# GAT layers of a graph network: scaling the gathered rows instead of the one-hot columns

## The diff under test

The one-hots stay as they are; the gathered rows are multiplied by the exponentials instead, into a new buffer `zs`, where each tile has 256 scaled columns and its 4 exponentials beside them. VectorE scales the even tiles in two operations of two tiles each, ScalarE the odd tiles in 16 operations. One 260-column matmul for each tile gives numerators and denominators. GpSimd's buffers are released by the scaling, not by the matmuls. `ex` has one buffer instead of two, so the exponentials of a group wait for the matmuls of the one before.

```diff
-        hots = scratch(G * HEADS * TW)
+        zs = scratch(G * (D + HEADS))
...
-        ex = [scratch(LANES) for u in range(2)]
...
+        by_tile = zs.rearrange("p (k w) -> p k w", k=G)
+        ex = by_tile[:, :, D:D + HEADS]
...
         # ScalarE
+                act.wait_ge(part_summed, v + 1)
                 act.wait_ge(diff_ready, v + 1)
-                nc.scalar.activation(ex[u], diff[u], ACT.Exp).then_inc(ex_ready, 1)
+                nc.scalar.activation(ex, lanes(diff[u]), ACT.Exp).then_inc(ex_ready, 1)
...
-                act.wait_ge(part_summed, v + 4)
                 act.wait_ge(ex_ready, v * 2 + 2)
-                for k in range(G // 2 + 1, G, 2):
+                for k in range(1, G, 2):
                     for h in range(HEADS):
-                        ins = nc.scalar.activation(weighted(k, h), one_hot(r, k), ACT.Copy,
-                                                   scale=ex[u][:, h * (G + 1) + k:h * (G + 1) + k + 1])
-                ins.then_inc(hots_act_ready, 1)
-                act.wait_ge(part_summed, v + 5)
+                        ins = nc.scalar.activation(by_tile[:, k, h * HF:(h + 1) * HF],
+                                                   zg[r][:, k * ZW + h * HF:k * ZW + (h + 1) * HF], ACT.Copy,
+                                                   scale=by_tile[:, k, D + h:D + h + 1])
+                ins.then_inc(zs_act_ready, 1)
+                act.wait_ge(part_summed, v + 2)
...
         # GpSimd
-                for q, released in ((0, half_summed), (1, part_summed)):
-                    pool.wait_ge(released, v + 1).then_inc(pool_go, 1)
+                for q in range(2):
+                    pool.wait_ge(zs_ready, v * 2 + 2).then_inc(pool_go, 1)
+                    if q == 1:
+                        pool.wait_ge(zs_act_ready, v + 1).then_inc(pool_go, 1)
                     for k in range(q, G, 2):
                         nc.gpsimd.indirect_dma_start(
...
         # TensorE, tile_sums
-                pe.wait_ge(hots_ready, v * 2 + (q + 1))
                 if q == 0:
+                    pe.wait_ge(zs_ready, v * 2 + 10)
                     pe.wait_ge(sums_ready, v + 1)
                 else:
-                    pe.wait_ge(hots_act_ready, v + 1)
-                for h in range(HEADS):
-                    for j in range(NB):
-                        k = 2 * j + q
-                        ins = nc.tensor.matmul(ps_part[j * TW:(j + 1) * TW, h * HF:(h + 1) * HF], weighted(k, h),
-                                               zg[r][:, k * ZW + h * HF:k * ZW + (h + 1) * HF],
-                                               start=(q == 0 and h == 0), stop=(q == 1), skip_group_check=True)
+                    pe.wait_ge(zs_act_ready, v + 5)
                 for j in range(NB):
                     k = 2 * j + q
-                    ins = nc.tensor.matmul(ps_part[j * TW:(j + 1) * TW, D:D + HEADS], one_hot(r, k),
-                                           lanes(ex[r % 2])[:, k, :], start=False, stop=(q == 1), skip_group_check=True)
+                    ins = nc.tensor.matmul(ps_part[j * TW:(j + 1) * TW, 0:D + HEADS], one_hot(r, k), by_tile[:, k, :],
+                                           start=(q == 0), stop=(q == 1), skip_group_check=True)
...
         # VectorE
+            def weighted_rows(r, tiles):
+
+                z = zg[r].rearrange("p (k w) -> p k w", k=G)[:, tiles, 0:D].rearrange("p k (h f) -> p k h f", h=HEADS)
+                out = by_tile[:, tiles, 0:D].rearrange("p k (h f) -> p k h f", h=HEADS)
+                weight = ex[:, tiles].rearrange("p k (h o) -> p k h o", o=1)
+                count = len(range(tiles.start, tiles.stop, tiles.step))
+                return V.tensor_tensor(out, z, weight.broadcast_to([P, count, HEADS, HF]), ALU.mult)
...
-                dve.wait_ge(part_summed, v + 4)
-                weighted_one_hots(r, 0)
-                weighted_one_hots(r, 1).then_inc(hots_ready, 1)
+                dve.wait_ge(part_summed, v + 1)
+                weighted_rows(r, slice(0, 3, 2)).then_inc(zs_ready, 1)
+                weighted_rows(r, slice(4, 7, 2)).then_inc(zs_ready, 1)
                 if ahead >= 1:
                     over_tiles(v + 1, 1 - u)
                 scale_first(v - 1, 1 - u, base)
-                weighted_one_hots(r, 0, 1).then_inc(hots_ready, 1)
                 add_window(v - 1, 1 - u, base)
```

More of the change, by code:

```diff
@@ L1294, in gat_stage @@
          er_ready, raw_ready, score_ready, eT_ready, ends_ready, lv_ready, state_ready, ini_ready, init_ready, fwd_ready,
-         max_ready, maxT_ready, diff_ready, ex_ready, hots_ready, hots_act_ready, half_summed, part_summed, sums_ready, scaled,
+         max_ready, maxT_ready, diff_ready, ex_ready, zs_ready, zs_act_ready, part_summed, sums_ready, scaled,
          summed, added) = [
@@ L1299, in gat_stage @@
                              "eT_ready", "ends_ready", "lv_ready", "state_ready", "ini_ready", "init_ready", "fwd_ready",
-                             "max_ready", "maxT_ready", "diff_ready", "ex_ready", "hots_ready", "hots_act_ready",
-                             "half_summed", "part_summed", "sums_ready", "scaled", "summed", "added")]
+                             "max_ready", "maxT_ready", "diff_ready", "ex_ready", "zs_ready", "zs_act_ready",
+                             "part_summed", "sums_ready", "scaled", "summed", "added")]
         block = ctx.enter_context(nc.Block())
@@ L1311, in one_hot @@
             return hot[r][:, at:at + TW]
-        def weighted(k, h):
-            at = (k * HEADS + h) * TW
-            return hots[:, at:at + TW]
+        by_tile = zs.rearrange("p (k w) -> p k w", k=G)
+        ex = by_tile[:, :, D:D + HEADS]
         @block.sync
@@ L1467, in step @@
                             bass.IndirectOffsetOnAxis(ap=idx[r][:, k:k + 1], axis=0)).then_inc(got[r], 16)
-            pool.sem_inc(half_summed, 4)
             all_steps(pool, last_quad, step)
@@ L1587, in _ @@
             pe.sem_inc(sums_ready, 1)
-            pe.sem_inc(part_summed, 4)
+            pe.sem_inc(part_summed, 1)
             pe.sem_inc(hotT_ready, 1)
@@ L1608, in step @@
                     line_up(v + 1)
-                tile_sums(v, r, 0).then_inc(half_summed, 1)
+                tile_sums(v, r, 0)
                 if ahead >= 1:
@@ L1780, in _ @@
             V.memset(node.zero, 0.0)
+            dve.sem_inc(zs_ready, 8)
+            dve.sem_inc(zs_act_ready, 4)
             dve.sem_inc(s_pR, 1)
```

## The computation

```python
def _gat_layer(x, W, al, ar, b, src, dst):          # HEADS = 4, ODIM = 64
    z = (x @ W).reshape(n, HEADS, ODIM)
    el = jnp.sum(z * al, axis=-1)
    er = jnp.sum(z * ar, axis=-1)
    e = leaky_relu(el[src] + er[dst], negative_slope=0.2)
    e_max = segment_max(e, dst, num_segments=n)
    ex = jnp.exp(e - e_max[dst])
    denom = segment_sum(ex, dst, num_segments=n)
    alpha = ex / denom[dst]
    msg = z[src] * alpha[:, :, None]
    out = segment_sum(msg, dst, num_segments=n)
    out = out + x.reshape(n, HEADS, ODIM) + b.reshape(HEADS, ODIM)
    return elu(out).reshape(n, 256)
```

## The kernel as it stood

| what | value |
|---|---|
| time, median of 3 runs | 3572.01 us (3570.28 to 3572.07) |
| the profiled execution | 3564.68 us, span 3562.9 us |
| busy, share of the span | PE 82%, POOL 71%, DVE 67%, PEld 61%, ACT 37% |
| granted TensorE clock, mean | 0.652 of full speed |

### Profiler output for the unedited kernel

The page is one execution under the profiler, slowest core; times in us unless marked ns, Lnnn a source line. Parts: engine busy times, 40 slices in busy tenths (PEclk is TensorE's granted clock), DMA queues, the critical chain, the costliest instruction groups (busy, mean ns, idle before and its releaser), DMA issues. The chain is left out here.

```text
span 3562.9 us, 105041 instructions
## 1 busy us (share of the span) xinstructions
PE 2931.6 (82%) x33900; PEld 2187.1 (61%) x33901; DVE 2373.2 (67%) x7260; ACT 1317.1 (37%) x4738; POOL 2538.0 (71%) x2519
## 2 busy tenths in 40 slices
PE   3688888888888859889889898975888888888886
PEld 2455555555555547767767676754666666666665
DVE  6587787878777736666666666654666666666665
ACT  3633333333333224444444444432333333333332
POOL 3277777777777647777777777746777777777773
PEclk9898898989899855555555555555555555555555
DMA  6744444444444434444444444434444444444443
GB/s 195 222 131 127 132 134 127 129 129 127 127 130 127 120 93 123 126 127 123 124 124 126 124 123 130 124 88 109 124 121 121 122 121 121 125 128 122 122 122 84
DMA packets 259185, 450.20 MB, mean 126 GB/s; under 512 B 83953, under 2 KB 162357, under 8 KB 259007
## 3 DMA queue, kind: packets, MB, share of 16 engines
q0 software_dynamic: 119808, 334.13, 33.9%
q1 hardware_dynamic: 139327, 115.47, 10.7%
HBM read 389.29 MB, written 60.10 MB: 126 GB/s over the span
## 5 line engine op out<-in xcount | busy, mean ns | idle before, releaser
L1465 POOL DMA_INDIRECT nodes<-z_rows,scratch x1664 | 1675.4, 1007 | 610.6 <-issue 484.1
L961 POOL DMA_INDIRECT scratch<-h_rows,scratch x832 | 830.9, 999 | 329.0 <-issue 309.5
L1542 PE MATMUL ge_part<-nodes,scratch 128*32 128x64 f32 x13312 | 444.3, 311 | 30.4 <-DVE scratch L1725 27.1
L1437 ACT COPY scratch<-ge_part 128x260 f32<-128x260 f32 x208 | 78.3, 377 | 959.3 <-PE ge_part L1547 959.3
L1542 PEld LDWEIGHTS ge_part<-nodes,scratch 128*32 128x32 f32 x13312 | 345.6, 166 | 68.3 <-DVE scratch L1725 42.7
L1099 DVE TENSOR_TENSOR nodes<-ce_w,scratch 128x768 f32<-128x768 f32 x416 | 377.1, 948 | 0.0
L1432 ACT ACTIVATE scratch<-scratch 128x32 f32<-128x32 f32 x1664 | 375.4, 309 | 0.1
L1005 PE MATMUL ce_part<-nodes,scratch 128*32 128x128 f32 (+1 forms) x6656 | 313.2, 336 | 71.0 <-DVE nodes L1099 70.8
L985 PE MATMUL ce_w<-fc_sb,scratch 64*128 64x256 f32 x1664 | 273.4, 453 | 97.8 <-ACT scratch L892 97.8
L1725 DVE TENSOR_TENSOR scratch<-scratch 128x256 f32<-128x256 f32 x624 | 242.2, 415 | 145.6 <-ACT ge_fac L1423 102.5
L1005 PEld LDWEIGHTS ce_part<-nodes,scratch 128*32 128x32 f32 x6656 | 200.7, 121 | 179.5 <-DVE nodes L1099 87.8
(11 more groups left out here) (217 smaller groups left out, 5505.0 us busy)
## 6 DMA issues: line engine op xcount, KB each, us to landing
nodes<-z_rows,scratch POOLq DMA_INDIRECT x1664
nodes<-hT SPq DMA_DIRECT2D x56, 256.0 KB
scratch<-x SPq DMA_DIRECT2D x52, 256.0 KB, 3.8
scratch<-h_rows,scratch POOLq DMA_INDIRECT x832
z_rows<-scratch SPq DMA_DIRECT2D x28, 264.0 KB
z_rows<-nodes SPq DMA_DIRECT2D x28, 264.0 KB
nodes<-x_skip SPq DMA_DIRECT2D x28, 256.0 KB, 3.0
x_rows<-nodes SPq DMA_DIRECT2D x28, 256.0 KB
```

Of the source, the lines that this page charges most:

```text
L961: nc.gpsimd.indirect_dma_start(xg[u][:, i * D:(i + 1) * D], None, m.h_rows, bass.IndirectOffsetOnAxis(ap=idx[r][:, k:k + 1], axis=0)).then ...
L1465: nc.gpsimd.indirect_dma_start(zg[r][:, k * ZW:(k + 1) * ZW], None, m.z_rows[layer], bass.IndirectOffsetOnAxis(ap=idx[r][:, k:k + 1], axis ...
L1542: ins = nc.tensor.matmul(ps_part[j * TW:(j + 1) * TW, h * HF:(h + 1) * HF], weighted(k, h), zg[r][:, k * ZW + h * HF:k * ZW + (h + 1) * HF ...
```

## On the chip

New time over old: 1.0052, so slower.

The kernel after takes 3,587.65 us, median of nine runs (3,581.76 to 3,603.91), against 3,572.04 us for the kernel before: about 16 us slower by the medians. The ratio over the runs is 1.0052, 95% interval 1.0036 to 1.0067, that is 13 to 24 us. Its runs lie 22 us apart, those of the kernel before 5 us; what spreads them was not found. Two more executions, the profiled one and one of 3,607.69 us, are not among the nine. The profiled execution took 3,583.21 us, with a span of 3,581.3 us, 18.4 us longer than the span before.

What follows compares the result with a forecast made beforehand. GpSimd's gathers were taken to bound the GAT layers; about 0.2 us a group over 208 groups, about 40 us, plus 5 for the tails, gave 3,615 us, range 3,560 to 3,665.

Steps and rivals of the forecast that it cites:

- the gathers set the pace: In the GAT layers GpSimd's 1,664 gathers set the pace; earlier buffer release and fewer, wider matmuls bring nothing.
- gathers are held by VectorE operations with two SBUF operands: Long gathers begin while VectorE reads two SBUF tiles: 1.96 us at the 128x512 operation, 1.20 inside the scaling pair.
- The scalings' term: VectorE's pair, widened to two 128x512 operations, catches a gather in nearly every group: net about 0.2 us a group.
- the third scaling: VectorE's third 128x256 scaling goes, worth about 0.05 us.
- the sum: Over the GAT layers, net about 0.2 us a group over 208 groups, about 40 us, plus 5 for tails: 3,615 us.
- The tails: Few steps after each layer's last gather see ScalarE's extra scaling work, about 2 us a step, some 5 us in all.
- The way to the other side: Removed scaling shortens VectorE's longest run by 0.4 us, could give back 0.2 us a group: near 3,535 us; faster: chance 0.2.

## Review

### Why the prediction missed

The kernel became about 16 us slower (3,587.65 against 3,572.04 us), where 43 were forecast. The main cause of the slowdown is that VectorE's scaling operations, which read two SBUF operands, hold up more of GpSimd's gathers. A hold is here what a gather takes over its usual 945 ns, put down to the VectorE operation running as it begins; the holds in the scalings, summed over the 1,664 gathers, rose from 16.6 to 57.4 us in the profiled executions. With the weights read from PSUM instead and all else of the change left in, they fell to 0.4 us and the kernel took 3,563.77 us, less than the kernel before.

**That the gathers set the pace held.** Inside a layer no gap between two gathers exceeds 0.31 us, before or after, and the gaps of each layer add up to 253 us in both kernels, so neither the earlier release of the buffers nor TensorE's fewer, wider matmuls had anything to give.

**That gathers are held by VectorE operations with two SBUF operands held.** Gathers that began inside a scaling pair (VectorE's two scalings of a group, one right behind the other) took 1.254 us on the mean in the changed kernel and 0.945 us when the pair, of the same length, took its weights from PSUM. The Trainium skill, "SBUF — State Buffer", section "Who interferes with whom", says that a VectorE instruction with two SBUF inputs contends with a GpSimd instruction that reads SBUF, and one with at most one SBUF input outside the two-port modes does not; these two means agree.

**The scalings' term came out right by luck.** The prediction put the net growth of the holds in the scalings at 0.2 us a group, 40 us over 208 groups, and 40.8 us were measured (16.6 to 57.4). But its own terms, 0.5 to 0.6 us a group in the new pair less about 0.2 in the old one and 0.05 in the third scaling (which the change takes out), give 0.25 to 0.35 us where each group has a gather caught, that is 52 to 73 us. And the pair's two levels were too high: the trace shows 0.04 us a group in the old pair, 0.04 in the third scaling and 0.28 in the new pair. About one gather a group did begin in the new pair (205 in 208 groups), as forecast, but only 150 took over 1.0 us. The pair isn't one unbroken hold: gathers that began 0.2 us into it were held 0.36 us on the mean, to about the seam between its two operations; those 0.4 us in, 0.73 us; the 37 that began 0.6 us in, at the seam, 0.03 us.

**The step that failed is the sum: it let every other hold stay as it was.** "The third 128x256 scaling goes, worth about 0.05 us. Net about 0.2 us a group" counts the scalings alone. But the ELU, one 128x512 operation for every four groups, had held gathers for 48.2 us in the kernel before, the largest item; after the change it held them for 19.3 us. All holds together rose by 10.3 us, not by 40. In layer 0 the next gather began 0.13 to 0.16 us into the ELU before (24 of 25) and about 0.85 us after its start now (24 of 25), when it was over; there the one-hot operations behind it caught most of those gathers instead (4.4 to 26.6 us). In layer 1 the ELU's holds fell little (24.0 to 18.4 us), and it was the one-hots' that fell (22.5 to 6.6 us). With the ELU's second operand moved to PSUM in both kernels, so that no ELU can hold a gather, they took 3,535.29 and 3,565.28 us: the change then costs 30.0 us. So the ELU hid some 11 to 14 us of its price (30.0 less the 18.6 that the ratio of 1.0052 gives, or less the 15.6 between the medians); by an estimate from the intervals of these runs that is uncertain by about 9 us. The one-hots' part in layer 1 is not the ELU's doing: between these two edited kernels their holds there fell as well (21.9 to 6.7 us).

What moved the gathers' starts against the ELU, the removed third scaling or the new order of hand-overs, was not tried. One run speaks against the longer holds of the pair as the only reason: with the weights in PSUM, where the pair held nothing, the ELU's holds were 25.4 us, also well below 48.2.

**The tails were sized right.** Some 5 us were forecast for the steps after each layer's last gather; the profile shows 3.8 and 1.4, and the two kernels with the ELU's operand in PSUM differ by 4.5 and 0.0. The remaining 3.4 us of the longer span lie ahead of the first gather of layer 0, in code that the change doesn't touch and whose time varies by more than that between profiles (1,280.5 to 1,286.0 us).

**The way to the other side** (gathers caught mostly in VectorE's longest unbroken run, so that dropping the third scaling there gives back 0.2 us a group) had its premise right. The third scaling, the ELU and the one-hots stand in that run, and held gathers for about 84 of the 105.5 us before. After the change their holds were about 31 us less (the third scaling's 8.6 gone, ELU and one-hots 75.1 to 52.5), while those of the pair rose by 49. So both ways came about at once: the prediction had set them against each other, and its sum should have added them. Whether dropping the third scaling is what lowered the rest was not tried.

**What lay behind the holds was not seen.** With the scalings' holds gone, layer 0 gained 3 us instead of 17, as GpSimd then waited there for VectorE's scaling to release buffers; with the ELU's holds gone too, it gained 1 us more (1,082.8 to 1,081.7), while layer 1 fell from 1,103.8 to 1,074.5 and 1,068.3 us. So holds are not all that the change can cost: with both operands in PSUM, where neither scalings nor ELU held a gather, the changed kernel took 3,552.14 us, and the kernel before with only the ELU's operand there 3,535.29. How much of this the extra ScalarE operation costs, which writes the weights to PSUM, was not separated.

### What to carry to other kernels

Where GpSimd's gathers set the pace, list which VectorE operations run when a gather begins, and take the second SBUF operand away from the largest: one operand of the ELU moved to PSUM gave 34 us (3,569.19 to 3,535.29) in the unchanged kernel, and needed nothing of this change. A cost that depends on where two engines' operations meet isn't additive: add up all such meetings before and let each of them move, or the term that you can see is counted in full and those that it displaces not at all. And a loop that shows no wait at all can be the next bound as soon as the first is relieved, as in layer 0 here.

### What the runs showed of the hardware

Whether a gather is held is settled as it begins: gathers that began 0.1 to 0.3 us before a scaling pair took their usual time, 0.942 to 0.947 us for the 8 of the changed kernel and 0.942 to 0.949 for the 70 of the kernel before, though the pair ran through most of it. VectorE paid little for it: the pair's operations took 688 ns on the mean with two SBUF operands and 680 ns with one of the two in PSUM. A hold can outlast the operation in which it began: in the kernel before, a gather that met the ELU (0.67 us long) took 1.96 us, 1.02 us over the usual; the one-hot operations that also read SBUF twice followed the ELU without a break:

```profile
2594.68 0.15 DVE L739 TENSOR_TENSOR scratch<-scratch 128x8 f32<-128x8 f32 x1
2594.76 0.27 DVE L1653 TENSOR_TENSOR scratch<-drop,scratch 128x128 f32<-128x128 f32 x1
2594.96 0.40 DVE L744 TENSOR_TENSOR scratch<-cols,scratch 128x256 f32<-128x256 f32 x1
```
